# Expert tiles finished in pairs, expert weights copied in one piece into a six-deep ring

### What is the reference?

```python
x = x + ga * attn(layernorm(x) * (1 + ca) + sa)      # 8 x 1024 tokens of 128 features
h = layernorm(x) * (1 + cb) + sb
logits = h @ Wr + br                                  # 8 experts, top 1
idx, gate = argmax(logits), softmax(logits)[idx]
y = gelu(h @ W1[idx] + b1[idx]) @ W2[idx] + b2[idx]   # 128 -> 512 -> 128
out = x + gb * gate * y
```

### What does the change do?

The copies of an expert's W1, W2, b1 and b2 become one copy of 1156 values, from one resident table into a ring of six places, and it stands four turns ahead of its tile where it stood three. The three finishing steps run once for two tiles, on 256 values, after the second of them; so two outputs of `second` share a bank of PSUM, of which three are used. Both tiles are released to the store together. The loop starts at turn 8 and still has five rounds. The hunks left out give `ffn1` and `ffn2` one table, rename the semaphore, drop the unused columns at the head of the two index tables, and index the gelu's bias in the new ring.

```diff
@@ -46,7 +46,10 @@
 EPS = 1e-5
 TANH_CLAMP = 20.0
 SOFTPLUS_CLAMP = 30.0
-W1C = F + FC + D
+B1 = 2 * F
+B2 = B1 + FC
+WC = B2 + D
+WRING = 6
 
 
 C_ID = 0
@@ -205,8 +208,7 @@
         w3r = sb("w3r", [P, N, DG])
         wr = sb("wr", [P, E])
         br = sb("br", [P, E])
-        ffn1 = sb("ffn1", [P, E, W1C])
-        ffn2 = sb("ffn2", [P, E, FC, D])
+        ffn = sb("ffn", [P, E, WC])
         ct = sb("ct", [P, B])
         c_work = sb("c_work", [P, 3, B])
         sc = sb("sc", [P, B])
@@ -291,9 +293,8 @@
         ys = in_u(RING, D)
         assert taken[0] <= NK * NQ * CH
 
-        w1s = x_in[:, :, :].rearrange("p c t -> p (c t)")[:, 0:4 * W1C].rearrange("p (q f) -> p q f", q=4)
-        w2s = x_in[:, :, :].rearrange("p c t -> p (c t)")[:, 4 * W1C:4 * (W1C + F)]\
-            .rearrange("p (q f d) -> p q f d", q=4, f=FC)
+        ws = x_in[:, :, :].rearrange("p c t -> p (c t)")[:, 0:WRING * WC].rearrange("p (q f) -> p q f", q=WRING)
+        assert WRING * WC <= NCH * J * D and RING % WRING == 0 and WRING % 2 == 0 and F == FC * D
 
         setup_room = row[:, :, :, :].rearrange("p q j r -> p (q j r)")
         sc_rep = setup_room[:, 0:B * P].rearrange("p (b m) -> p b m", b=B)
@@ -407,7 +407,7 @@
         AHEAD = 3
         LN1 = ((0, 1), (1, 2), (2, 3), (3, 6), (6, NCH))
         CHUNKS = dict(total=NCH, slots=SLOTS, ring=2, loop_from=3, rounds=5, turns=(-3, NCH + 4))
-        TILES = dict(total=NT, slots=TILE_SLOTS, ring=RING, loop_from=6, rounds=(NT - 9) // RING,
+        TILES = dict(total=NT, slots=TILE_SLOTS, ring=RING, loop_from=8, rounds=(NT - 9) // RING,
                      turns=(-4, NT + 4))
         assert 3 + 5 * 2 <= NCH - 3 and NT % RING == 0
 
@@ -415,7 +415,11 @@
 
 
         N_W = 13
-        y_banks = (ps_o, ps_x, ps_d[3], ps_d[2])
+        y_banks = (ps_o, ps_x, ps_d[3])
+
+        def y_bank(t):
+
+            return y_banks[t.q // 2 % 3]
 
         def load_ring(e, table, at, limit):
 
@@ -802,21 +806,22 @@
 
                 def first():
                     e.wait_ge(xst_ready, t.n + 1)
-                    e.wait_ge(w1s_ready, t.n + 1)
+                    e.wait_ge(ws_ready, t.n + 1)
                     if t.has(2):
                         e.wait_ge(hid_ready, t.n - 1)
                     for f in range(FC):
                         ins = e.matmul((ps_0, ps_1)[t.q % 2][:, f * P:(f + 1) * P],
-                                       w1s[:, t.q % 4, f * P:(f + 1) * P], xst[:, t.q % 2, :], start=True, stop=True)
+                                       ws[:, t.q % WRING, f * P:(f + 1) * P], xst[:, t.q % 2, :], start=True, stop=True)
                     ins.then_inc(hid_psum, 1)
 
                 def second():
                     e.wait_ge(hid_ready, t.n + 1)
-                    e.wait_ge(w2s_ready, t.n + 1)
-                    if t.has(4):
-                        e.wait_ge(v_y, 2 * t.n - 7)
+                    if t.has(6):
+                        e.wait_ge(v_y, t.n - 5 - t.q % 2)
+                    at = t.q % 2 * D
                     for f in range(FC):
-                        ins = e.matmul(y_banks[t.q % 4][:, 0:D], hid[:, t.q % 2, f, :], w2s[:, t.q % 4, f, :],
+                        ins = e.matmul(y_bank(t)[:, at:at + D], hid[:, t.q % 2, f, :],
+                                       ws[:, t.q % WRING, F + f * D:F + (f + 1) * D],
                                        start=(f == 0), stop=(f == FC - 1))
                     ins.then_inc(y_psum, 1)
                 return [(-4, turn), (0, first), (5, second)]
@@ -1166,44 +1171,46 @@
             then(e.tensor_reduce(tile_w[:, 2, :], past[:, 1, :, :], AX.X, ALU.add))
             then(e.scalar_tensor_tensor(out=tile_w[:, 3, :], in0=tile_w[:, 0, :], scalar=-float(P),
                                         in1=tile_w[:, 2, :], op0=ALU.mult, op1=ALU.add))
-            e.scalar_tensor_tensor(out=tile_start[:, 2:], in0=tile_w[:, 3, :], scalar=total[:, 0:1],
+            e.scalar_tensor_tensor(out=tile_start[:, :], in0=tile_w[:, 3, :], scalar=total[:, 0:1],
                                    in1=tile_w[:, 4, :], op0=ALU.add, op1=ALU.mult)
-            e.tensor_copy(tile_expert[:, 3:], tile_w[:, 1, :]).then_inc(table_ready, 1)
+            e.tensor_copy(tile_expert[:, :], tile_w[:, 1, :]).then_inc(table_ready, 1)
             e.wait_ge(table_ready, 1)
             e.wait_ge(ffn_in, 64)
-            before, expert_of = picker(e, tile_expert, 3, 3, E - 1)
+            before, expert_of = picker(e, tile_expert, 0, 4, E - 1)
 
             def tile_steps(t):
                 def fetch():
 
                     x = expert_of(t)
-                    if t.has(4):
-                        e.wait_ge(v_y, 2 * t.n - 7)
-                    e.tensor_copy(w1s[:, t.q % 4, :], ffn1[:, bass.ds(x, 1), :].rearrange("p o f -> p (o f)"))\
-                        .then_inc(w1s_ready, 1)
-                    if t.has(4):
-                        e.wait_ge(y_psum, t.n - 3)
-                    e.tensor_copy(w2s[:, t.q % 4, :, :], ffn2[:, bass.ds(x, 1), :, :].rearrange("p o f d -> p (o f) d"))\
-                        .then_inc(w2s_ready, 1)
-
+                    if t.has(WRING):
+                        e.wait_ge(y_psum, t.n - 5)
+                        e.wait_ge(v_y, t.n - 5 - t.q % 2)
+                    e.tensor_copy(ws[:, t.q % WRING, :], ffn[:, bass.ds(x, 1), :].rearrange("p o f -> p (o f)"))\
+                        .then_inc(ws_ready, 1)
+
+                if t.q % 2 == 0:
+                    return [(-13, fetch)]
+                pair = slice(t.q - 1, t.q + 1)
 
                 def finish_1():
                     e.wait_ge(y_psum, t.n + 1)
                     if t.has(RING):
+                        e.wait_ge(stored[t.q - 1], 16 * t.round)
                         e.wait_ge(stored[t.q], 16 * t.round)
-                    e.tensor_tensor(ys[:, t.q, :], y_banks[t.q % 4][:, 0:D], w1s[:, t.q % 4, F + FC:W1C], ALU.add)\
+                    e.tensor_tensor(ys[:, pair, :], y_bank(t)[:, 0:2 * D].rearrange("p (a d) -> p a d", a=2),
+                                    ws[:, (t.q - 1) % WRING:(t.q - 1) % WRING + 2, B2:WC], ALU.add).then_inc(v_y, 1)
+
+                def finish_2():
+                    e.wait_ge(v_y, t.n)
+                    e.tensor_tensor(ys[:, pair, :], ys[:, pair, :], xs[:, pair, 2 * D:3 * D], ALU.mult)\
                         .then_inc(v_y, 1)
 
-                def finish_2():
-                    e.wait_ge(v_y, 2 * t.n + 1)
-                    e.tensor_tensor(ys[:, t.q, :], ys[:, t.q, :], xs[:, t.q, 2 * D:3 * D], ALU.mult)\
-                        .then_inc(v_y, 1)
-
                 def finish_3():
-                    e.wait_ge(v_y, 2 * t.n + 2)
-                    e.tensor_tensor(ys[:, t.q, :], ys[:, t.q, :], xs[:, t.q, D:2 * D], ALU.add).then_inc(y_ready, 1)
-
-                return [(-9, fetch), (6.8, finish_1), (7.4, finish_2), (8, finish_3)]
+                    e.wait_ge(v_y, t.n + 1)
+                    e.tensor_tensor(ys[:, pair, :], ys[:, pair, :], xs[:, pair, D:2 * D], ALU.add)\
+                        .then_inc(y_ready, 2)
+
+                return [(-13, fetch), (6.8, finish_1), (7, finish_2), (7.2, finish_3)]
 
             pipeline(e, tile_steps, before=before, **TILES)
```

More of the change, by code:

```diff
@@ L270, in build @@
         tile_w = sb("tile_w", [P, 5, NT])
-        tile_expert = sb("tile_expert", [P, NT + 3], I32)
-        tile_start = sb("tile_start", [P, NT + 2], I32)
+        tile_expert = sb("tile_expert", [P, NT], I32)
+        tile_start = sb("tile_start", [P, NT], I32)
         room = u[:, :, :, :].rearrange("p k q c -> p (k q c)")
@@ L393, in build @@
         xst_ready = sem("xst_ready")
-        w1s_ready = sem("w1s_ready")
-        w2s_ready = sem("w2s_ready")
+        ws_ready = sem("ws_ready")
         hid_psum = sem("hid_psum")
@@ L475, in _ @@
             e.dma_start(x_in[:, 2:NCH, :], a["x"][2:NCH].rearrange("c p t -> p c t")).then_inc(x_here[2], 16)
[L476 to L479, removed]
+            e.dma_start(ffn[:, :, F:B1].rearrange("p e (f d) -> p e f d", f=FC), a["ffn_W2"]).then_inc(ffn_in, 16)
+            e.dma_start(ffn[:, :, 0:F], a["ffn_W1"]).then_inc(ffn_in, 16)
+            e.dma_start(ffn[:, :, B1:B2], a["ffn_b1"]).then_inc(ffn_in, 16)
+            e.dma_start(ffn[:, :, B2:WC], a["ffn_b2"].rearrange("(o e) d -> o e d", o=1)
                         .to_broadcast([P, E, D])).then_inc(ffn_in, 16)
@@ L489, in _ @@
             e.wait_ge(pad_sent, 16 * E)
-            before, start_of = picker(e, tile_start, 2, 4, E * REGION - P)
+            before, start_of = picker(e, tile_start, 0, 4, E * REGION - P)
             def tile_load(t):
@@ L639, in gelu @@
                     ins = e.activation(hid[:, t.q % 2, f, :], (ps_0, ps_1)[t.q % 2][:, f * P:(f + 1) * P], ACT.Gelu,
-                                       bias=w1s[:, t.q % 4, F + f:F + f + 1])
+                                       bias=ws[:, t.q % WRING, B1 + f:B1 + f + 1])
                 ins.then_inc(hid_ready, 1)
```

### Where does the old version spend its time?

The page is one execution under the profiler, slowest core; times in us unless marked ns, Lnnn a source line. Parts: engine busy times, 40 slices in busy tenths (PEclk is TensorE's granted clock), DMA queues, the critical chain, the costliest instruction groups (busy, mean ns, idle before and its releaser), DMA issues.

```text
span 730.8 us, 12506 instructions
## 1 busy us (share of the span) xinstructions
PE 546.3 (75%) x3252; PEld 309.9 (42%) x3252; DVE 523.8 (72%) x1555; ACT 500.7 (69%) x997; POOL 447.8 (61%) x268
## 2 busy tenths in 40 slices
PE   1766567596796886976978879766463699999993
PEld 1422122233233333433333333322223698999993
DVE  2454697978787878688778787777846466786683
ACT  1235777888888889789789798884620566666662
POOL 0001666577968778679688687686844155665563
PEclk9766797797887978978879779786665799999997
DMA  8910000000100101101001011010012454534440
GB/s 264 360 39 1 0 0 1 0 35 10 44 13 32 43 0 43 43 0 43 22 22 43 0 43 43 1 44 12 33 44 76 127 140 125 143 107 139 116 122 3
DMA packets 25310, 43.48 MB, mean 59 GB/s; under 512 B 5677, under 2 KB 17712, under 8 KB 25153
## 3 DMA queue, kind: packets, MB, share of 16 engines
q1 hardware_dynamic: 18880, 26.32, 12.3%
q0 software_dynamic: 6400, 16.82, 6.4%
HBM read 24.74 MB, written 18.91 MB: 60 GB/s over the span
## 4 chain that ended last, share of the span: by engine, by line
PE 54%; DVE 17%; ACT 13%; issue 10%; DMA 2%; POOL 2%; SPq 1%; DVEq 1%; ACTq 0%; POOLq 0%
PE ps_d L728 9%; PE ps L809 8%; DVE u L991 8%; PE ps_o L736 5%; ACT u L579 5%; PE ps L693 4%; PE ps_d L819 3%; PE ps L694 3%; PE ps_o L712 3%; PE ps L679 2%; ACT u L586 2%; PE ps L698 2%; PE ps_o L819 2%; PE ps_x L819 2%; PE ps L702 2%
## 5 line engine op out<-in xcount | busy, mean ns | idle before, releaser
L1220 POOL TENSOR_TENSOR u<-u,crep 128x1024 f32<-128x1024 f32 x128 | 299.4, 2361 | 174.6 <-ACT u L586 174.3
L991 DVE SCALAR_TENSOR_TENSOR u<-ps_d,a_pos,u 128x512 f32<-128x512 f32 x256 | 181.3, 742 | 29.7 <-ACT u L579 29.2
L579 ACT ACTIVATE u<-ps_d,a_neg 128x512 f32<-128x512 f32 x256 | 161.9, 691 | 14.5 <-PE ps_d L728 11.2
L728 PE MATMUL ps_d<-delta,consts 32*128 32x512 f32 x512 | 99.0, 852 | 71.1 <-DVE u L991 71.1
L586 ACT ACTIVATE u<-u 128x1024 f32<-128x1024 f32 x128 | 133.7, 1058 | 20.0 <-DVE u L991 20.0
L1240 POOL DMA_INDIRECT out_dram<-u x72 | 84.6, 1175 | 72.5 <-DVE u L1204 45.9
L639 ACT ACTIVATE u<-ps,x_in 128x128 f32<-128x128 f32 x288 | 82.2, 368 | 50.2 <-PE ps L809 47.6
L809 PE MATMUL ps<-u,x_in 128*128 128x128 f32 x576 | 77.6, 278 | 7.8 <-issue 6.5
L1231 POOL DMA_INDIRECT rows<-row,slot x64 | 63.6, 994 | 27.8 <-issue 16.5
L809 PEld LDWEIGHTS ps<-u,x_in 128*128 128x128 f32 x576 | 71.3, 195 | 8.9 <-issue 7.3
L728 PEld LDWEIGHTS ps_d<-delta,consts 32*128 32x128 f32 x512 | 25.8, 237 | 105.0 <-DVE u L991 96.0
(11 more groups left out here) (168 smaller groups left out, 948.3 us busy)
## 6 DMA issues: line engine op xcount, KB each, us to landing
u<-rows SPq DMA_DIRECT2D x72, 192.5 KB, 2.5
ffn<-ffn_W_dram SPq DMA_DIRECT2D x2, 2048.0 KB, 20.3
x_in<-x_dram SPq DMA_DIRECT2D x1, 3584.0 KB, 15.1
rows<-pad SPq DMA_DIRECT2D x8, 192.5 KB, 4.8
out_dram<-u POOLq DMA_INDIRECT x72, 2.8
rows<-row,slot POOLq DMA_INDIRECT x64, 2.8
consts<-consts_dram SPq DMA_DIRECT2D x1, 760.0 KB, 4.9
x_in<-x_dram SPq DMA_DIRECT2D x2, 256.0 KB, 4.3
```

Source lines behind the costliest of these rows:

```text
L579: e.activation(u[:, k, qd, :], ps_d[i % NQ][:, :], ACT.Exp, scale=a_neg[:, NK * qd + k:NK * qd + k + 1]).then_inc(e_ready, 1)
L728: e.matmul(ps_d[qd][:, :], sel[rows_of, k, :], delta[rows_of, c.q, :], start=True, stop=True).then_inc(rep_ready, 1)
L991: e.scalar_tensor_tensor(out=u[:, k, qd, :], in0=ps_d[i % NQ][:, :], scalar=a_pos[:, g:g + 1], in1=u[:, k, qd, :], op0=ALU.mult, op1=ALU.a ...
L1220: e.tensor_tensor(u[:, k, q0:q1, :], u[:, k, q0:q1, :], crep[:, c.q, :].unsqueeze(1).broadcast_to([P, q1 - q0, CH]), ALU.mult)\
```

### How fast was the old version?

| what | value |
| --- | --- |
| time, median of 3 | 730.86 us |
| profiled execution | 732.61 us, its span 730.8 us |
| granted TensorE clock, mean of the span | 0.826 |
| busy of the span | PE 75%, VectorE 72%, ScalarE 69%, GpSimd 61% |
| 610 to 650 us: busy | PE 36.58, VectorE 28.38, ScalarE 25.01, GpSimd 22.48 us of 40.00, clock 1.00 |
| 650 to 700 us: busy | PE 46.94, VectorE 37.39, ScalarE 32.46, GpSimd 29.42 us of 50.00, clock 1.00 |
| copy of W1, b1, b2 (L1182, 644 values) | x72, mean 496 ns |
| copy of W2 (L1186, 512 values) | x72, mean 421 ns |
| one finishing step (L1204, 128 values) | x72, mean 293 ns; 20.8 us of idle before it put down to issue |
| VectorE tensor_tensor of 504 values (L1161) | 0.68 us |
| chain, the turn that enters the loop's first round | `first` groups start at 588.52 and 591.75 us |

### What was expected?

The prediction took TensorE to bound the expert stage, stopping at each round for late weights: 730.9 us, less 8.8 for the stops, plus 1.7 at the end, made 723.8 us, range 720.8 to 728.5.

### Faster or slower?

The edit saved 0.64% of the run time.

| what | before | after |
| --- | --- | --- |
| time, median | 729.38 us (7 runs) | 725.73 us (7 runs, 722.36 to 726.61) |
| ratio after / before, 95% interval | | 0.9936 [0.9915, 0.9957] |
| time in the second set of runs, median | 731.02 us (17 runs) | 724.08 us (8 runs) |
| ratio there, 95% interval | | 0.9907 [0.9880, 0.9933] |
| profiled execution and its span | 732.61 us, 730.8 us | 722.36 us, 720.5 us |

The kernel is 4.7 us faster by the ratio of the first set (0.64% of 729.38) and 6.8 us by that of the second. The spans of the two profiled executions differ by 10.3 us, and only part of that belongs to the change: 8.68 us less in the stage, 1.69 us more in the tail, so 7.0 us less. The other 3.3 us lie ahead of the stage, which began at 572.47 in one execution and at 569.16 in the other.

The account below looks back on a forecast made before the run.

Parts of the forecast that it names:

- the stop of TensorE: Expert stage, every twelve tiles: TensorE waits for late weights behind VectorE's register loads, losing 2.0 us; the profile says issue.
- TensorE's own branch: Rival at the loop: TensorE's branch and refill make the stop, only the tail is left, 732.5 us; no separate chance given.
- one more turn of lead: Weight copy at a round start: 1.90 us more lead should make TensorE's stop vanish.
- 8.8 us less in the stage: Expert stage, round starts: gain taken as 8.8 us, from 9.3 us worked out.
- 1.7 us more in the tail: End of the kernel: three steps, 0.8 us to GpSimd and two stores in sequence put the last store 1.7 us later.
- the loss of 2.0 us at one round start: Expert-stage round starts: 2.0 us saved at each of four, besides 1.3 us at the first.
- The sum: Whole kernel: 730.9 us less 8.8 us for the stop plus 1.7 us at the end, giving 723.8 us.
- The margin: Round start: VectorE needs 8.3 us until the weights are copied, TensorE needs them after five turns, 9.5 us.
- The single copy: VectorE's weight copy of 1156 values: 0.79 us by the slopes between known sizes.
- the stop of VectorE: Start of a round: VectorE stands still while loading twelve registers, counted as 4.24 us after the change too.
- Pairs and the single copy: VectorE's lighter load buys nothing otherwise, as TensorE bounds the rest; at the end the pair costs 1.7 us.

### Why was the prediction right, and where its numbers were off?

The main cause of the gain: TensorE no longer waits for the weights at the start of each round of the loop. Once per twelve tiles VectorE stands still for 4.06 to 4.38 us while it loads twelve registers and checks them, and the weight copy behind that stop came 1.3 to 1.8 us too late for TensorE. With the copy one turn earlier it is in time, and the stage from the second tile's turn to the last matmul fell from 147.66 to 138.98 us, with the idle time at the round starts from 7.81 to 0 us.

- The prediction read the stop of TensorE, most of which the profile puts down to issue, as a wait for weights and not as TensorE's own branch: right. With the register loads of VectorE done twice, and TensorE's program as it was, VectorE's stop went from 4.24 to 8.31 us, TensorE's from about 1.6 to 5.3 us per round, and the kernel took 756.68 us. TensorE started 0.10 us behind the end of the copy in both kernels, in every round. And once the weights were in time, its groups crossed a round start 1.89 us apart, so its own branch costs nothing there.
- It said that one more turn of lead removes the stop: right. The kernel before with the ring of six, the lead of four and the table moved so that the loads start at entry 12 as before, and nothing else of the change, had no idle time at the round starts and took 719.7 us beside 729.6. The changed kernel with the lead taken back to three turns took 727.1 us beside 729.6, with 2.96 us of idle time.
- The sizes: 8.8 us less in the stage were forecast and 8.7 us were found; 1.7 us more in the tail (the last two stores behind a joint finish), and it was 1.69 us. That 8.8 meets 8.7 so closely is in part luck. The prediction added up 9.3 us, with the loss of 2.0 us at one round start taken for four, and went down to 8.8 without a reason. The idle times and 0.24 us per slower group make 9.0 us (2.0 us at one start, 1.6 to 1.9 at the others), and a second profile of the changed kernel had a stage of 140.01 us, so only 7.65 us less. The sum, 7.1 us less, fits the second set of runs (ratio 0.9907, 6.8 us) and is larger than the first gave (0.9936 [0.9915, 0.9957], 4.7 us). Part of it may be the clock at the beginning of the stage, which made that 1 us and was 0.86 of full speed over the first 10 us before and 0.82 and 0.72 in two profiles after; and the stage began anywhere from 566.9 to 572.5 us over eight profiles. Why the first set gave less stays open.
- The margin was mis-sized. The prediction counted 8.3 us of VectorE's work against 9.5 us of TensorE's, so 1.2 us to spare. In the third round VectorE took 8.57 us, from the start of the finish at 629.06 to the end of the copy at 637.63, and 0.82 us were left. The single copy itself took 0.76 us, near the 0.79 that was worked out; 0.21 us of idle time stands between a finish and the copy behind it, which the sum left out. The second round had 0.66 us to spare and the first none: there the copy ended at 592.77 and the matmuls started 0.11 us behind it, as in every late round before, though this cost only about 0.1 us.
- What the prediction took as fixed and is not: the stop of VectorE. It was 4.05 to 4.38 us in every kernel whose twelve entries start at 12, 24, ..., and 5.99 to 6.29 us in two kernels where they start at 13 or 11. The difference lies in the load instruction, 2.76 to 3.02 us in place of 0.85 to 1.00; the register operations and assertions behind it are the same. One entry took most of the gain: the lead alone with entries from 13 took 728.5 us beside 731.0, and the changed kernel with a lead of three and entries from 11 took 744.5 us beside 731.0. Shifting the table by one column brought these two to 719.7 and 727.1 us beside 729.6. The full change with a shifted table was not run.
- Pairs and the single copy: the prediction gave them nothing on the path but the tail. That holds beside the longer lead, since the lead with the deeper ring alone takes 8.4 us off the stage and the whole change 8.7 us; with a lead of three they and the later start of the loop still save 4.85 of 7.81 us of idle time. A finishing step for two tiles takes 0.42 us where two take 2 x 0.29. The Trainium skill, page "VectorE: DVE Perf Modes", section on the TRN2 errata, says that VectorE's operations on SBUF sources pay a fixed extra latency per instruction; the trace agrees that a large part of a step is fixed, with 0.13 us more for 128 more values on top of 0.29. VectorE was not the limit there, so with the lead of four the saving bought next to nothing, while the tail paid 1.69 us. Against the kernel before, the lead with the deeper ring alone reached a ratio of 0.9847 [0.9799, 0.9896], and the whole change 0.9936 and 0.9907 in two other sets of runs.

### What carries over to other kernels?

When an engine stops once per round of a loop and the profile says "issue", look at the last step that each of its suppliers finished before it starts again: a supplier that loads registers at the loop's head is late by that stop. The cure is lead, in turns, of more than the stop and the supplier's work around it: here a lead of three turns, 5.7 us, did not cover a stop of 4.2 us, as in the changed kernel the stop and the steps on both sides of it took 8.6 us together. Grouping the last steps of a pipeline saves instructions on an engine that has time anyway and lengthens the end; check which engine is full first. When a lead is changed, look at where in its table each round's registers start, as this moved the stop by 1.9 us here. And look inside such a stop, at the sequencer's own instructions for the source line: most of this one was not the load but the operations and assertions on each loaded value. Whether leaving out the bounds shortens it is the next thing to try; no run here did.

### What did the runs show of the hardware?

- Loading twelve consecutive 32-bit table entries from SBUF into VectorE's registers, with bounds given, adds 4.07 us (8.31 less 4.24) in which VectorE does nothing else. The load instruction takes 0.85 to 1.00 us of it; the rest is twelve register operations and twelve assertions, about 0.28 us per register. The load instruction takes 2.76 to 3.02 us when the entries start at 11 or 13 (plus multiples of 12) and not at 12. The shift of the table by one column alone, in two kernels, switched the stop between 6.1 and 4.2 us. Which boundary matters was not tried.
- TensorE's granted clock fell from 1.00 to 0.50, the level of 1.2 GHz, behind a stop of 5.25 us, and a group of eight passes took 2.05 us instead of 1.06 as the timeline counts them; it was back at 1.00 within 6 us. Behind stops of up to 1.8 us it stayed at 1.00 and the group took 1.13 us. With the lead of three and entries from 11 the stops were 2.24 to 3.45 us, and the clock fell there too: to 0.59 over the 3 us behind the stop of 2.33 us. The Trainium skill, "TensorE: Matmul & The Clock Gate", section "What's actually happening", says that "the default state is throttled, and activity releases the throttle"; the rows agree, and it made the kernel with the doubled stop some 11 us slower than its idle time alone. Running without stops for 128 us cost no clock: it was 1.00 from 580 us to the end of the matmuls.
